# A residual block on 8 cores: which engine copies the second layer's sums out of PSUM

## The chip, the cores and the metric

One Trainium2 chip, 8 cores, one program on all of them. Each core computes 32 of the 256 output channels for all 32 images; the cores don't exchange data. The metric is the device time of the slowest core in microseconds. Before the change it is 446.22 us, the median of 3 runs (444.98 to 447.47).

## The reference

A residual block of two layers on x, 32 images of 256 channels of 28 x 28 pixels, fp32. Both layers binarize their input and weights.

```python
a1 = binary_activation(x)                  # alpha * (sign((x - beta) / alpha) + beta)
out = batchnorm(conv3x3(a1, binarize_weight(w1)), g1, b1) + x
x1 = maxout(out, pos1, neg1)               # pos * relu(out) - neg * relu(-out)
a2 = binary_activation(x1)
out = batchnorm(conv3x3(a2, binarize_weight(w2)), g2, b2) + x1
return maxout(out, pos2, neg2)
```

The batch norms take mean and variance over all images and pixels of a channel, so each layer's convolution of every image has to be done before its first normalized value.

## The kernel before

The program has three phases. In the first (to about 270 us) each core computes the first layer's convolution for all 256 channels, since the second layer needs them all, and keeps the result of the 32 images as 16-bit integers in `conv`. In the second phase (about 270 to 422 us) one loop over m, written out by hand on each engine, normalizes image m, adds its input, takes the sign, and runs the second layer for the core's own 32 channels. Four images are a quad: their 4 x 32 output channels fill the 128 partitions. The third phase normalizes the second layer and stores the output.

The second phase in detail, for image m; every engine has its own sequence, and all order between engines is by semaphores:

- TensorE spreads the correction sums of the image into PSUM for either half of the channels (`spread`, L466), for the upper half after it has put the input x there by an fp32 matmul (`finish_input`, L515). It waits for `fin_used`, that is for the image before to have been read out of that bank.
- VectorE runs `larger_sign(m - 3)` (L956: the maximum of two sign tensors, 128 x 1568 fp16, both in SBUF), then `normalize(m, 0)` and `normalize(m, 1)` (L943: one half each, `conv` from SBUF and the spread sums from PSUM, result to `late`). Between these two stands what belongs to a quad, by the step (m - START) % QUAD, so that image 8 is the third of the first quad and image 12 that of the second: step 0 `own_branch` (L962), and `own_maxout` (L966, both inputs in SBUF) behind the second normalization; step 1 the copy of the channel sums (L977); step 2 `copy_z2` (L971); step 3 `add_upper` (L951) and `statistics2` (L994).
- GpSimd runs `add_input(m)` (L1170: the lower half of x added to `late`, 128 x 784 fp32, all in SBUF) once `normalize(m, 0)` is done, and in between the box sums of a quad (L1158, L1159, L1162).
- ScalarE runs `signs2(m)`, four activations per image (L704 and L706, once for each half). It waits for `q2_ready` of m - 1, that is for `larger_sign(m - 2)`, for `x_added` and `fin_used`. VectorE's `larger_sign(m)` waits for `signs_done`.
- TensorE's products of the second layer (`products2`, L543) are put in between, 18 units of 8 matmuls per quad, spread over the four images behind `m = START + 4 g`, the last two units in the next quad. `spread2(g)` (L554) adds the correction and signals `z2_done`. A quad's sums fill two of three PSUM banks in turn (`z2_bank`), and the products that begin a bank wait on `z2_copied` for the quad that had it before.

`copy_z2(g)` takes a quad's sums, 2 x (128 x 392) fp32, out of PSUM into `z2(g)`, a part of `conv` that is no longer needed. VectorE does it for quads 0 to 6 at m = 12, 16, ... 36 (step 2 of the next quad), and `statistics2(g)` reads the copy one image later. The last quad's sums are read for the statistics out of PSUM, and ScalarE copies them (L780), after it has waited for these statistics (`z2_stat`). START is 6, QUAD is 4, QUADS is 8.

Of the kernel before, what the change touches and what calls it, by code (L numbers as in the profile page):

```python
# [16 lines left out]
IMAGES, CHANNELS, SIDE = 32, 256, 28  # L17
# [6 lines left out]
TILE = ROWS * SIDE  # L24
QUAD = 128 // OWN
QUADS = IMAGES // QUAD
# [18 lines left out]
START = 6  # L45
# [9 lines left out]
AHEAD = 2  # L55

LAG = 3

W1_PARTS = 3

# [13 lines left out]
def binary_resnet_block(nc, x, w1, w2, params, ident16, rows16, const32, out):  # L74
    fp32, bf16, fp16, i16 = mybir.dt.float32, mybir.dt.bfloat16, mybir.dt.float16, mybir.dt.int16
    ACT = mybir.ActivationFunctionType
# [3 lines left out]
    with ctx:  # L80
# [3 lines left out]
        def sem(name):  # L84
            return ctx.enter_context(nc.semaphore(name))
# [84 lines left out]
        def z2(g):  # L170
            return conv[:, QUAD * g, :, :].rearrange("p o f -> p (o f)").bitcast(fp32)
# [7 lines left out]
        def inner(n):  # L179
            whole = q[:, n % Q_SLOTS, 0:HALVES * PLANE].rearrange("p (h a b) -> p h a b", h=HALVES, b=PAD_COLS)  # L180
            return whole[:, :, 1:SIDE + 1, COL0:COL0 + SIDE]
# [8 lines left out]
        def halves_of(n):  # L190

            return range(2 * (n - LAG), 2 * (n - LAG) + 2) if n >= LAG else range(0)

# [9 lines left out]
        def z2_bank(g, r):  # L203

            k = 2 * g + r
            if k == 2 * QUADS - 1:
                return prod[:, 1, 0, :]
            return prod[:, 2, k % 3, :] if k % 3 < 2 else term[:, 1, :]
# [21 lines left out]
        def upper_by_vector(m):  # L230

            return (m - START) % QUAD == QUAD - 1

        def chan_quad(n):

            return n // QUAD if n >= QUAD and n % QUAD == 1 else None
# [53 lines left out]
        z2_done = sem("z2_done")  # L290
        first_done = sem("first_done")
        z2_copied = sem("z2_copied")
# [80 lines left out]
        def _(pe):  # L373
# [186 lines left out]
            for n in range(IMAGES):  # L560
                if chan_quad(n) is not None:
                    channel_sums(0, chan_quad(n), n=n)
                if n == LAG:
                    pe.wait_ge(identb_loaded, 16)
# [68 lines left out]
        def _(act):  # L633
# [16 lines left out]
            def take_root(nth, to, of):  # L650
                act.wait_ge(var_ready, nth + 1)
                nc.scalar.activation(to, of, ACT.Sqrt).then_inc(root_ready, 1)

            def copy_place(nth):
                act.wait_ge(rows_turned, nth + 1)
                bank = term[:, 0 if nth == 1 else 1, :].bitcast(bf16)
                if nth == 1:
                    nc.scalar.activation(place2[:, :], bank[:, 0:128], ACT.Copy).then_inc(place_ready, 1)
                else:
                    whole, first = place[:, :, :, :].rearrange("p j o m -> p (j o m)"), HALVES * 128  # L660
                    if nth == 2:
                        nc.scalar.activation(whole[:, 0:first], prod[:, 2, 0, :].bitcast(bf16)[:, 0:first],
                                             ACT.Copy).then_inc(place_ready, 1)
                        act.wait_ge(rows_turned, nth + 2)
                        whole, bank = whole[:, first:], bank[:, first:]
                    nc.scalar.activation(whole, bank, ACT.Copy).then_inc(place_ready, 1)
# [10 lines left out]
            def square(n, o):  # L677
                act.wait_ge(stat_used, 2 * n + o + 1)
                nc.scalar.activation(z[:, o, :], z[:, o, :], ACT.Square,  # L679
                                     accum_out=zsq[:, o, n:n + 1]).then_inc(squared, 1)  # L680
# [8 lines left out]
            def signs2(m):  # L689

                slot = m % V_SLOTS
                if m == 0:
                    act.wait_ge(maxout_ready, 1)
                    act.wait_ge(group_done, GROUPS * IMAGES)
                if m >= Q_SLOTS:
                    act.wait_ge(q2_used, (m - Q_SLOTS) // QUAD + 1)
                if m >= 2:
                    act.wait_ge(q2_ready, m - 1)
                for o in (1, 0):
                    if o == 0:  # L700
                        act.wait_ge(x_added, m + 1)
                    else:
                        act.wait_ge(fin_used, 2 * m + 2)
                    nc.scalar.activation(inner(m)[:, o, :, :], late[:, slot, o, :].rearrange(rc, c=SIDE), ACT.Sign,  # L704
                                         bias=bias_sign[:, o:o + 1], scale=scale_pos[:, o:o + 1])
                    last = nc.scalar.activation(other_sign[:, m % 2, o * PIX:(o + 1) * PIX], late[:, slot, o, :],  # L706
                                                ACT.Sign, bias=bias_sign[:, o:o + 1], scale=scale_neg[:, o:o + 1])
                last.then_inc(signs_done, 1)

            act.dma_start(prm[:, :], params).then_inc(prm_loaded, 16)  # L710
            act.dma_start(c16[:, :], ident16).then_inc(c16_loaded, 16)
            act.dma_start(identb[:, :], rows16[:, 0:128].bitcast(bf16)).then_inc(identb_loaded, 16)
# [17 lines left out]
            for n in range(IMAGES):  # L730
                if chan_quad(n) is not None:
                    copy_channel_sums(chan_quad(n))
                if n == TURN2:
                    act.wait_ge(w2turned, 1)
                    act.wait_ge(maxout_ready, 1)
                    for h in range(HALVES):
# [3 lines left out]
                                             scale=flip[:, h:h + 1]).then_inc(w2_ready, 1)  # L740
                if n == LAG:
                    copy_place(0)
# [23 lines left out]
                for k in halves_of(n)[1:]:  # L766
                    square(k // 2, k % 2)
                if n == LAG:
                    take_root(1, root[:, 0:1], t[0][:, 0:1])
# [3 lines left out]
            take_root(2, root, t[0])  # L773
            copy_place(2)

            for m in range(IMAGES):
                signs2(m)
            act.wait_ge(z2_stat, QUADS)
            for r in range(2):
                last = nc.scalar.activation(z2(QUADS - 1)[:, TILE * r:TILE * r + TILE], z2_bank(QUADS - 1, r)[:, 0:TILE],  # L780
                                            ACT.Copy)
            last.then_inc(z2_copied, 1)
            take_root(3, root[:, 0:1], t[0][:, 0:1])
            act.wait_ge(final_ready, 1)
            for g in range(QUADS):
# [7 lines left out]
                last = nc.scalar.activation(bend_to, bend_in, ACT.Relu, bias=bias2)  # L793
                if g not in LINE_BY_POOL:
                    last = nc.scalar.activation(line_to, bend_in, ACT.Identity, bias=linbias2, scale=lin2)
# [3 lines left out]
        def _(dve):  # L799
            ts, tt, stt = nc.vector.tensor_scalar, nc.vector.tensor_tensor, nc.vector.scalar_tensor_tensor  # L800
            copy = nc.vector.tensor_copy
# [152 lines left out]
            def larger_sign(m):  # L954
                dve.wait_ge(signs_done, m + 1)
                tt(inner(m), inner(m), other_sign[:, m % 2, :].rearrange("p (o r c) -> p o r c", o=HALVES, c=SIDE),  # L956
                   ALU.max).then_inc(q2_ready, 1)

            def own_branch(g):
                for j in range(QUAD):  # L960
                    dve.wait_ge(own_moved[j], 16 * (g + 1))
                ts(spare(g, 0), x1(g), 0.0, own_bend, ALU.max, ALU.mult).then_inc(straight_ready, 1)  # L962

            def own_maxout(g):
                dve.wait_ge(straight_ready, g + 1)
                stt(x1(g), x1(g), own_neg, spare(g, 0), ALU.mult, ALU.add).then_inc(x1_ready, 1)  # L966

            def copy_z2(g):
                dve.wait_ge(z2_done, g + 1)
                for r in range(2):  # L970
                    last = copy(z2(g)[:, TILE * r:TILE * r + TILE], z2_bank(g, r)[:, 0:TILE])  # L971
                last.then_inc(z2_copied, 1)

            def copy_channel_sums2(g):
                dve.wait_ge(chan_done, QUADS + g + 1)
                dve.wait_ge(box_ready, QUADS + g)
                copy(vert[:, 0:BAND], term[:, 0, 0:BAND]).then_inc(chan_copied, 1)  # L977
# [96 lines left out]
            for m in range(IMAGES + 3 * QUAD):  # L1074
                g, step = (m - START) // QUAD, (m - START) % QUAD
                if 0 <= m - 3 < IMAGES:
                    larger_sign(m - 3)
                if m < IMAGES:
                    normalize(m, 0)
                if step == 0 and 0 <= g < QUADS:  # L1080
                    own_branch(g)
                if step == 1 and 0 <= g < QUADS:
                    copy_channel_sums2(g)
                    if g == QUADS - 1:
                        last_box_sums()
                if step == 2 and 0 <= g - 1 < QUADS - 1:
                    copy_z2(g - 1)
                if m < IMAGES and upper_by_vector(m):
                    add_upper(m)
                if step == 3 and 0 <= g - 1 < QUADS and m < IMAGES:  # L1090
                    statistics2(g - 1)
                if m < IMAGES:
                    if upper_by_vector(m):
                        dve.wait_ge(upper_added, m // QUAD + 1)
                    normalize(m, 1)
                if step == 0 and 0 <= g < QUADS:
                    own_maxout(g)
                if step == 3 and 0 <= g - 1 < QUADS and m >= IMAGES:
                    statistics2(g - 1)
            norm_coefficients2()  # L1100
            ts(diagonal, ident32, scale2, None, ALU.mult).then_inc(diagonal_ready, 1)
            for k in range(QUADS + AHEAD):
                if k < len(ON_VECTOR):
                    g = ON_VECTOR[k]
# [3 lines left out]
                if k >= AHEAD:  # L1108
                    g = k - AHEAD
# [156 lines left out]
```

## Time and profile before

| what | value |
|---|---|
| median of 3 runs | 446.22 us (444.98 to 447.47) |
| the profiled execution | 446.06 us |
| its span, slowest core (core 2) | 444.3 us |
| spans of the 8 cores | 440.4 to 444.3 us |
| busy share of the span: TensorE, VectorE, ScalarE, GpSimd | 85%, 90%, 77%, 33% |
| busy us of the same | 377.3, 400.1, 341.9, 145.3 |
| copies in question (L971) | 14, of 0.55 us each, from 320.5 to 416.7 us |

The time of an execution is its span and 1.8 us around it. The profile is of the slowest core, and times in it count from the span's start. Engines are named PE (TensorE's matmuls), PEld (its weight loads), DVE (VectorE), ACT (ScalarE) and POOL (GpSimd). Busy is the time from an instruction's start to its end, whatever the engine did in it; instructions of one engine overlap a little, so the distance from one start to the next is shorter than a duration. In a timeline neighbouring equal instructions are merged, with their count behind the x, and square brackets give the idle time of the engine before them and what ended it. PEclk is the granted clock of TensorE as a share of 2.4 GHz.

### The profile page before, as it was taken

The numbers are of one execution on the slowest core, as the hardware profiler recorded it, in microseconds if no ns is written. First come the engines' busy times: TensorE is split into PE (matmuls) and PEld (weight loads), VectorE is DVE, ScalarE is ACT, GpSimd is POOL, SyncE is SP. The second block draws the span as 40 slices with busy tenths as digits, with TensorE's granted clock in tenths as the row PEclk, the third lists the DMA queues.
The fourth block names the chain that finished last, engine by engine and source line by source line (L and its number), as shares of the span: only waits on it lengthen the run. The fifth ranks groups of instructions, "written<-read, shape, count | busy, mean of one in ns | idle before, by whom it ended". The sixth has DMA issues, their size and how long they took to land. (4 is left out here: it accounts for less than half of the span.)

```text
span 444.3 us, 8401 instructions; the slowest of 8 cores (440.4 to 444.3 us)
## 1 busy us (share of the span) xinstructions
PE 377.3 (85%) x3281; PEld 188.4 (42%) x3281; DVE 400.1 (90%) x630; ACT 341.9 (77%) x430; POOL 145.3 (33%) x137
## 2 busy tenths in 40 slices
PE   0199699999999999999999834889998899888963
PEld 0155355545555455555555412234444344344531
DVE  4579998989989899898998987599999999999786
ACT  1988778788888888888875655889889789789155
POOL 7001204431040310403104004437566475576022
PEclk9999899999999999999999955589999999999968
DMA  7977242424324243242060002776867768651006
GB/s 206 337 206 253 72 147 74 145 75 145 114 104 147 74 145 123 95 146 72 2 215 4 0 1 81 244 214 192 250 180 221 212 179 238 215 151 29 3 37 253
DMA packets 18279, 62.22 MB, mean 140 GB/s; under 512 B 2624, under 2 KB 3008, under 8 KB 18112
## 3 DMA queue, kind: packets, MB, share of 16 engines
q1 hardware_dynamic: 17664, 61.45, 43.5%
q8 instruction: 26, 0.43, 0.4%
q10 hardware_dynamic: 576, 0.24, 0.2%
q14 instruction: 13, 0.11, 0.1%
HBM read 55.26 MB, written 3.21 MB: 132 GB/s over the span
## 5 line engine op out<-in xcount | busy, mean ns | idle before, releaser
L500 PE MATMUL prod<-q,w1t 128*128 128x392 f16 (+3 forms) x1152 | 205.1, 332 | 0.9 <-ACT w1t L726 0.6
L500 PEld LDWEIGHTS prod<-q,w1t 128*128 128x128 f16 x1152 | 107.7, 98 | 85.3 <-issue 14.6
L1170 POOL TENSOR_TENSOR late<-late,xs 128x784 f32<-128x784 f32 x32 | 61.3, 1914 | 71.9 <-DVE late L943 71.4
L704 ACT ACTIVATE q<-late,small 128x784 f16<-128x784 f32 x64 | 66.2, 1035 | 18.8 <-DVE q L956 10.6
L674 ACT ACTIVATE late<-prod 128x784 int16<-128x784 f32 x64 | 52.7, 823 | 28.1 <-PE prod L500 28.0
L943 DVE SCALAR_TENSOR_TENSOR late<-conv,small,prod 128x784 f32<-128x784 int16 x64 | 64.9, 1020 | 8.2 <-PE prod L466 8.1
L906 DVE TENSOR_TENSOR conv<-conv,late 128x1568 int16<-128x1568 int16 x64 | 66.7, 1041 | 0.1
L913 DVE SCALAR_TENSOR_TENSOR late<-conv,term 128x784 f32<-128x784 int16 x60 | 57.9, 965 | 9.5 <-PE term L466 7.9
L706 ACT ACTIVATE w1t<-late,small 128x784 f16<-128x784 f32 x64 | 65.8, 1028 | 0.0
L1151 POOL TENSOR_TENSOR vert<-sums 128x420 f16<-128x420 f16 x8 | 7.3, 910 | 178.2 <-ACT sums L686 178.2
L898 DVE SCALAR_TENSOR_TENSOR late<-late,prod 128x784 int16<-128x784 int16 x64 | 61.8, 965 | 3.9 <-ACT late L674 3.9
L679 ACT ACTIVATE late<-late 128x784 f32<-128x784 f32 x64 | 54.4, 850 | 3.4 <-DVE late L913 3.4
L642 ACT ACTIVATE q<-xs,small 128x1568 f16<-128x1568 f32 x32 | 54.0, 1686 | 0.4 <-DMA xs<-x 0.4
L515 PE MATMUL prod<-xs,c 128*128 128x392 f32 x96 | 43.7, 584 | 11.0 <-DVE late L943 10.9
L956 DVE TENSOR_TENSOR q<-q,w1t 128x1568 f16<-128x1568 f16 x32 | 40.1, 1253 | 0.7 <-ACT w1t L706 0.7
L543 PE MATMUL prod<-q,w2t 128*32 128x378 f16 (+3 forms) x792 | 37.7, 327 | 2.2 <-DVE conv L971 2.2
L674 ACT ACTIVATE conv<-prod 128x784 int16<-128x784 f32 x32 | 26.4, 824 | 16.1 <-PE prod L500 16.1
L898 DVE SCALAR_TENSOR_TENSOR conv<-conv,prod 128x784 int16<-128x784 int16 x32 | 30.9, 966 | 0.5 <-ACT conv L674 0.4
L515 PEld LDWEIGHTS prod<-xs,c 128*128 128x128 f32 x96 | 18.6, 215 | 28.4 <-DVE late L943 19.9
L466 PE MATMUL prod<-box,place 64*128 64x392 f16 x136 | 24.1, 365 | 7.5 <-DVE late L943 6.0
L543 PEld LDWEIGHTS prod<-q,w2t 128*32 128x32 f16 x792 | 19.1, 96 | 15.1 <-issue 3.9
L466 PE MATMUL term<-box,place 64*128 64x392 f16 x120 | 20.7, 341 | 3.5 <-DVE late L913 3.5
(164 smaller groups left out, 356.1 us busy)
## 6 DMA issues: line engine op xcount, KB each, us to landing
xs<-x SPq DMA_DIRECT2D x32, 784.0 KB, 4.4
xs<-x SPq DMA_DIRECT2D x64, 392.0 KB, 4.4
conv<-late SPq DMA_DIRECT2D x32, 98.0 KB, 4.2
out<-conv SPq DMA_DIRECT2D x8, 392.0 KB, 2.6
conv<-w SPq DMA_DIRECT2D x6, 384.0 KB, 8.9
conv<-w SPq DMA_DIRECT2D x1, 1152.0 KB, 17.3
c<-const ACTq DMA_DIRECT2D x1, 128.0 KB, 10.8
masks<-rows SPq DMA_DIRECT2D x1, 98.0 KB, 16.6
```

The source lines that it names most:

```text
L500: last = nc.tensor.matmul(prod[:, i, r, 0:TILE].rearrange(rc, c=SIDE)[:, part[0], part[1]], w1c[:, GROUP_CHUNKS * i + c, :], window(n, h, ...
L515: nc.tensor.matmul(prod[:, 1, r, 0:TILE], ident32, xs[:, m % X_SLOTS, 1, TILE * r:TILE * r + TILE], start=True, stop=False)
L543: last = nc.tensor.matmul(z2_bank(g, r)[OWN * j:OWN * j + OWN, 0:TILE].rearrange(rc, c=SIDE)[:, part[0], part[1]], w2t[:, h, tap, :], wind ...
L674: nc.scalar.activation(to.rearrange("p (r c) -> p r c", r=2), prod[:, i, :, 0:TILE], ACT.Copy, scale=1.0 / PACK).then_inc(upper_ready, 1)
L679: nc.scalar.activation(z[:, o, :], z[:, o, :], ACT.Square, accum_out=zsq[:, o, n:n + 1]).then_inc(squared, 1)
L704: nc.scalar.activation(inner(m)[:, o, :, :], late[:, slot, o, :].rearrange(rc, c=SIDE), ACT.Sign, bias=bias_sign[:, o:o + 1], scale=scale_ ...
L706: last = nc.scalar.activation(other_sign[:, m % 2, o * PIX:(o + 1) * PIX], late[:, slot, o, :], ACT.Sign, bias=bias_sign[:, o:o + 1], scal ...
L898: stt(to.rearrange("p (r c) -> p r c", r=2), up.rearrange("p (r c) -> p r c", r=2), -PACK, prod[:, i, :, 0:TILE], ALU.mult, ALU.add).then_ ...
L906: tt(whole, whole, hl[:, n % 2, i - 1, :, :].rearrange("p o f -> p (o f)"), ALU.add).then_inc(ready, 1)
L913: stt(z[:, o, :].rearrange("p (r c) -> p r c", r=2), conv[:, n, o, :].rearrange("p (r c) -> p r c", r=2), 1.0, bank[:, :, 0:TILE], ALU.mul ...
L943: stt(late[:, slot, o, :].rearrange("p (r c) -> p r c", r=2), conv[:, m, o, :].rearrange("p (r c) -> p r c", r=2), scale[:, o:o + 1], prod ...
L1170: tt(late[:, slot, 0, :], late[:, slot, 0, :], xs[:, m % X_SLOTS, 0, :], ALU.add).then_inc(x_added, 1)
```

## The change

ScalarE gets `copy_z2`, and VectorE loses it. In ScalarE's sequence the copy of quad g stands ahead of the signs of image 10 + 4 g (g = 0 to 5); the copy of quad 6 comes after the last image's signs, and that of quad 7 after the wait for the statistics, as before. The instruction is an activation with the function Copy, two per quad, as ScalarE used for quad 7. The semaphores are the same: wait for `z2_done`, signal `z2_copied`. VectorE's statistics stay where they are and wait for `z2_copied`. The number of copies and their sizes don't change.

```diff
+Z2_AT = START + QUAD
@@ ScalarE
+            def copy_z2(g):
+                for r in range(2):
+                    last = nc.scalar.activation(z2(g)[:, TILE * r:TILE * r + TILE], z2_bank(g, r)[:, 0:TILE], ACT.Copy)
+                last.then_inc(z2_copied, 1)
+
...
-            for m in range(IMAGES):
-                signs2(m)
+            for m in range(IMAGES + QUAD):
+                g = (m - Z2_AT) // QUAD
+                if (m - Z2_AT) % QUAD == 0 and 0 <= g < QUADS - 1:
+                    act.wait_ge(z2_done, g + 1)
+                    copy_z2(g)
+                if m < IMAGES:
+                    signs2(m)
             act.wait_ge(z2_stat, QUADS)
-            for r in range(2):
-                last = nc.scalar.activation(z2(QUADS - 1)[:, TILE * r:TILE * r + TILE], z2_bank(QUADS - 1, r)[:, 0:TILE],
-                                            ACT.Copy)
-            last.then_inc(z2_copied, 1)
+            copy_z2(QUADS - 1)
@@ VectorE
-            def copy_z2(g):
-                dve.wait_ge(z2_done, g + 1)
-                for r in range(2):
-                    last = copy(z2(g)[:, TILE * r:TILE * r + TILE], z2_bank(g, r)[:, 0:TILE])
-                last.then_inc(z2_copied, 1)
...
-                if step == 2 and 0 <= g - 1 < QUADS - 1:
-                    copy_z2(g - 1)
```

## Rows read from the trace of the kernel before

**Rows 1.** The page: span, and busy us, share and instructions of each engine.

```profile
span 444.3 us, 8401 instructions; the slowest of 8 cores (440.4 to 444.3 us)
...
PE 377.3 (85%) x3281; PEld 188.4 (42%) x3281; DVE 400.1 (90%) x630; ACT 341.9 (77%) x430; POOL 145.3 (33%) x137
```

**Rows 2.** Busy us by stretches: length, then PE, PEld, DVE, ACT, POOL.

```profile
302.75:306.58 3.83, 3.83 (x69) 1.74 (x72) 3.83 (x4) 3.83 (x5) 2.64 (x2) 1.00 0.79 241
319.57:323.40 3.83, 3.83 (x68) 1.73 (x70) 3.83 (x6) 3.83 (x5) 2.64 (x2) 1.00 0.80 207
...
319.57:337.29 17.72, 15.84 (x224) 7.32 (x222) 17.72 (x22) 15.29 (x17) 10.95 (x7) 1.00 0.70 206
```

**Rows 3.** The chain that ended last: start, us on it, what.

```profile
408.21 0.96 DVE conv L971 x2
```

**Rows 4.** The copies' line: duration in ns, least, median and most.

```profile
L971 DVE COPY conv<-prod x10: 550/553/561, 320.5 to 416.7; 128x392 f32<-128x392 f32 x10
```

**Rows 5.** Timeline of VectorE: start, us, line, operation, what it writes and reads.

```profile
302.75 1.96 DVE L943 SCALAR_TENSOR_TENSOR late<-conv,small,prod 128x784 f32<-128x784 int16 x2
304.63 2.03 DVE L956 TENSOR_TENSOR q<-q,w1t 128x1568 f16<-128x1568 f16 x1
...
319.57 1.02 DVE L943 SCALAR_TENSOR_TENSOR late<-conv,small,prod 128x784 f32<-128x784 int16 x1
320.51 1.03 DVE L971 COPY conv<-prod 128x392 f32<-128x392 f32 x2
321.46 1.02 DVE L943 SCALAR_TENSOR_TENSOR late<-conv,small,prod 128x784 f32<-128x784 int16 x1
322.40 1.08 DVE L956 TENSOR_TENSOR q<-q,w1t 128x1568 f16<-128x1568 f16 x1
...
401.83 1.70 DVE L966 SCALAR_TENSOR_TENSOR conv<-conv,prm 128x784 f32<-128x784 f32 x1
...
412.17 0.98 DVE L956 TENSOR_TENSOR q<-q,w1t 128x1568 f16<-128x1568 f16 x1 [0.66 <-ACT w1t L706]
```

**Rows 6.** Timeline of GpSimd in the same stretches.

```profile
303.94 1.89 POOL L1170 TENSOR_TENSOR late<-late,xs 128x784 f32<-128x784 f32 x1 [1.95 <-DVE late L943]
305.77 1.59 POOL L1158 TENSOR_TENSOR hor<-vert 128x392 f16<-128x392 f16 x1
...
320.76 1.88 POOL L1170 TENSOR_TENSOR late<-late,xs 128x784 f32<-128x784 f32 x1 [1.95 <-DVE late L943]
322.60 1.58 POOL L1158 TENSOR_TENSOR hor<-vert 128x392 f16<-128x392 f16 x1
...
400.60 2.10 POOL L1170 TENSOR_TENSOR late<-late,xs 128x784 f32<-128x784 f32 x1 [1.94 <-DVE late L943]
```

**Rows 7.** Timeline of ScalarE: image 30's first signs, the last signs, last copies.

```profile
404.50 1.05 ACT L704 ACTIVATE q<-late,small 128x784 f16<-128x784 f32 x1 [1.09 <-issue]
...
411.11 1.03 ACT L706 ACTIVATE w1t<-late,small 128x784 f16<-128x784 f32 x1
422.01 0.50 ACT L780 ACTIVATE conv<-term 128x392 f32<-128x392 f32 x1 [9.87 <-DVE zst L994]
422.40 0.49 ACT L780 ACTIVATE conv<-prod 128x392 f32<-128x392 f32 x1
```

**Rows 8.** Timeline of TensorE at image 12, at quad 5's sums, and the end.

```profile
319.85 0.34 PE L466 MATMUL prod<-box,place 64*128 64x392 f16 x2
...
401.84 0.33 PE L554 MATMUL term<-box,place 64*128 64x392 f16 x1
...
409.22 3.12 PE L543 MATMUL prod<-q,w2t 128*32 128x392 f16 x72 [2.21 <-DVE conv L971]
412.16 2.31 PE L452 MATMUL term<-q,sel 128*32 128x420 f16 x48
...
421.03 0.34 PE L554 MATMUL prod<-box,place 64*128 64x392 f16 x1
```

**Rows 9.** Stretches at the end of the phase: granted clock is the first number after POOL's.

```profile
422.00:424.00 2.00, 0.38 (x2) 0.30 (x2) 1.41 (x6) 0.89 (x2) 0.00 (x0) 1.00 0.00 0
424.00:426.00 2.00, 0.00 (x0) 0.00 (x0) 1.48 (x12) 0.20 (x1) 0.00 (x0) 0.66 0.00 0
```

## The prediction

> **What bounds the kernel now.** I read the views in this order: the page, the busy time by stretches, the chain of waits, then the timelines of VectorE, GpSimd, ScalarE and TensorE side by side.
>
> The page has VectorE as the busiest engine, 90% of the span against 77% for ScalarE [rows 1]. A quad of the second phase takes 17.72 us, and VectorE is busy for all 17.72 of it, ScalarE for 15.29 and TensorE for 15.84 [rows 2]. So the first reading is simple: VectorE sets the pace, the change takes work from it, and ScalarE has 2.4 us free per quad. The second reading has to ask what VectorE's busy time is made of. The larger-sign operation (L956) takes between 0.98 and 2.03 us for one and the same shape [rows 5]. A duration that differs so for equal work holds a wait inside it, and the profile books that wait as busy.
>
> The wait can be read by laying VectorE's rows beside GpSimd's [rows 5, 6]. L956 at 322.40 lasts to 323.48; the GpSimd addition L1170 began at 320.76 and ended at 322.64; the difference is 0.84. L956 at 304.63 lasts to 306.66, and L1170 ended at 305.83: 0.83. L966 at 401.83 lasts to 403.53, L1170 ended at 402.70: 0.83. Three operations, asked for between 0.2 and 1.2 us before the GpSimd operation ended, all end 0.83 or 0.84 after it. VectorE's operations with two inputs in SBUF stand still while GpSimd's addition runs, and then need about 0.83. The normalizations (L943) and the copies in question (L971) lie beside the same additions and keep their 1.02 and 0.55 [rows 4, 5]: they read PSUM.
>
> GpSimd's addition itself is released by the first half's normalization of the same image: that starts at 319.57 and the addition at 320.76, 1.19 later; at 302.75 and 303.94 it is 1.19 again [rows 5, 6]. So from the start of an image's first normalization to the end of the next L956 there is a path of 1.19 + 1.88 + 0.83 = 3.90 us on which no copy out of PSUM lies.
>
> **The change, step by step.**
>
> (1) Five of the copies, quads 0 to 4. Each quad's two copies stand on VectorE between the two normalizations of the quad's third image, and cost 2 x 0.48 = 0.96 us in VectorE's order (the chain of waits gives 0.96 for such a pair) [rows 3, 4]. VectorE's own order there is 0.95 normalization, 0.96 copies, 0.95 normalization: 2.85 to the request of L956. Without the copies the request comes at 1.9, but L956 cannot begin before GpSimd's addition ends at 3.07. So I expect L956 to be longer by what the copies were: 1.08 becomes 2.03, and the quad keeps its 17.7.
>
> The trace holds this experiment already. Image 8 is the third image of the first quad, where there is nothing to copy yet. From 302.75 VectorE has its two normalizations and at once L956, of 2.03 us, and the next image starts at 306.58. Image 12 has the two copies between the same operations, L956 is 1.08, and the next image starts at 323.40. Both stretches are 3.83 us, one with 4 VectorE instructions and one with 6 [rows 2, 5]. The copies' cost is therefore 0 per quad, covered by the GpSimd addition. If that cover were gone the five would be worth 5 x 0.96 = 4.8. I take 0, since the nearest row is the same place in the same loop.
>
> By the Trainium skill (page "SBUF — State Buffer", section "SBUF: two separate sides") VectorE and GpSimd share one pair of SBUF ports under an exclusive lock, which whoever starts first holds for the whole instruction, and a VectorE operation with two SBUF inputs wants it. That speaks against the gain of this change; by it the sum stays at 446, and by adding up busy time it would be 441. [...]
>
> (2) What stands late next at that place is TensorE: image 12's second normalization could move from 321.46 to 320.51, and the matmuls it reads (L466) end at 320.19 [rows 8], so it is not held. Nothing else was waiting for it: GpSimd waits for the first half only, and ScalarE reaches this image's signs after L956 anyway.
>
> (3) The same copies on ScalarE. The last quad's copies show the price: starts at 422.01 and 422.40, 0.49 for the last, 0.88 in all [rows 7]. The other bound is VectorE's 0.96 to 1.03. They go ahead of the signs of image 10, 14 and so on, and before that image ScalarE sits idle for 1.09 us, since its signs wait for L956 of two images earlier (row 404.50; it recurs in each quad) [rows 7]. Both bounds fit. The sums are there: the last matmul of quad 5 (L554) ends at 402.2, ScalarE is free at 403.4 [rows 7, 8], so the new wait on z2_done holds nobody; queued behind it are the signs of that image alone. Cost 0. If the copies took 0.4 more than the opening, only the last two images' signs would carry it to the end, 0.4 once, since in the middle of the phase VectorE takes an image's signs one whole image later and never stands idle for them [rows 2]. TensorE's waits on z2_copied are met sooner than now.
>
> (4) The sixth copy, at 408.21, is on the chain that ended last: TensorE stood 2.2 us for it, and went on at 409.22 [rows 3, 8]. After the change that wait is gone, and TensorE does its 72 matmuls from 407.0, not 409.2. But its channel sums after them need L956 of the last image, which starts at 412.17 and ends at 413.15 [rows 5]. That one waits for ScalarE's last signs, 411.11 + 1.03 = 412.14 [rows 7], and these are 8 operations in a row from 404.50, which L956 of image 28 released: nothing on this path moves by (1). The second half of the channel sums starts now at about 412.16 + 2.31 / 2 = 413.31 [rows 8], afterwards at 413.17. Gain 0.1, and 1.9 us of TensorE's idle time merely moves from 407 to 411. VectorE's L956 of image 30 comes sooner, and then VectorE waits for the last one.
>
> (5) The seventh copy moves to ScalarE, which has been idle since 412.14. TensorE works without a break from 412.16 to 421.37 [rows 8], nothing on that way reads the copy, and the statistics of quad 6 can only come sooner: 0. Quad 7's copy stays where it was. No DMA is moved, and neither queue of SyncE or GpSimd is passed.
>
> Sum: the profiled execution took 446.06 us, 444.3 of span and 1.8 around it; its time is 0.16 below the median of the three runs, 446.22. 446.06 - 0 - 0.1 = 446.0.
>
> **The rivals.**
>
> Full gain: the lock is not what holds L956 after the change, and VectorE's order sets the pace. Five pairs of copies at 0.96 and the 0.1: 446.06 - 4.9 = 441.2. For it speaks that VectorE has no idle time in all of the phase; against it the equal stretches [rows 2].
>
> Part of the gain: the meeting of L956 and L1170 slips in some quads, as the order of GpSimd's queue settles otherwise once the second normalization comes sooner. Half of 4.8: 443.6. Against it: image 8 was followed by the same GpSimd operations at the same distances [rows 6].
>
> Slower, GpSimd goes first: after the change L956 waits from 1.2 us before L1170 ends, and GpSimd's next operation, L1158, is queued as L1170 ends (322.60). If GpSimd took the ports for it, L956 would wait for it as well. L1158 ends 0.7 to 0.8 after L956 has given way (323.48 to 324.18), so 0.8 in each of five quads: 446.06 + 4.0 = 450.1. It decides at the moment when L1170 ends. Against it: at 305.83 the same three met, with VectorE waiting 1.2 us, and VectorE went first; L1158 was the one that stretched, to 1.59 [rows 5, 6].
>
> Slower, TensorE's clock: with the idle time at 411.3 to 413.2 the granted clock could fall before the last quad's products, 414.47 to 421.37 [rows 8], and at 1.2 instead of 2.4 GHz these 6.9 us would be twice as long: 452.9. Against it: the 2.2 us of idle time at 407 left the clock at full speed, and it was lowered only from 424 to 426, after TensorE had done almost nothing since 421.37 [rows 9].
>
> **How the numbers follow.** No change to speak of: 0.83. Full gain: 0.05. Part: 0.05. GpSimd first: 0.04. Clock: 0.03. A measurement of this kernel can tell about 0.5%, 2.2 us, from no change. Of the part of the gain most lies beyond that, so faster 0.09; the two slower cases lie beyond, 0.07; same 0.84. The three runs lie within 445.0 to 447.5, and the median after can lie as far; the range is 444.2 to 447.6, and leaves out the cases of more than 2 us, 0.17 in all. The unknown costs (0.4 on ScalarE, 0.1 at the end) are within it.
>
> **What would show it.** Right: VectorE's busy time over a quad stays 17.7, with 20 instructions instead of 22; one L956 in four is 2.0 us where it was 1.08; the opening of 1.09 on ScalarE shrinks to some 0.2 with two operations of 0.49 in it; TensorE's wait of 2.2 us for the copy is gone, and a wait of about 1.9 us for L956 appears at 411.3. Wrong: quads of 16.8 us (full gain), L1158 ending before L956 (GpSimd first), a granted clock of 0.5 ahead of 421, or idle time of VectorE for signs in the middle of the phase.

## The result and the profile after

The changed kernel takes 447.81 us (median of 20 runs, 446.29 to 448.91), the kernel before 446.14 us (median of 20, 444.98 to 447.47). The ratio is 1.0034, with a 95% interval of 1.0023 to 1.0044: slower by 1.5 us, where I had forecast no change. 447.81 lies just above the range. With 20 runs of each the interval is 0.1% to either side, where the prediction had counted on 0.5%.

The page of the changed kernel, against [rows 1]:

```profile
span 445.0 us, 8401 instructions; the slowest of 8 cores (442.2 to 445.0 us)
...
PE 376.0 (85%) x3281; PEld 187.8 (42%) x3281; DVE 398.5 (90%) x616; ACT 346.8 (78%) x444; POOL 145.1 (33%) x137
```

14 instructions have gone from VectorE to ScalarE. On the slowest core of each, ScalarE's busy time rises by 4.9 us and VectorE's falls by 1.6 only, though 14 copies of 0.55 us left it. The stretches from image 12's first normalization on, on core 4, against [rows 2]:

```profile
318.88:322.70 3.82, 3.82 (x68) 1.75 (x70) 3.82 (x4) 3.82 (x5) 2.63 (x2) 1.00 0.82 244
318.88:336.58 17.70, 15.84 (x224) 7.32 (x222) 17.70 (x20) 16.04 (x19) 10.93 (x7) 1.00 0.71 201
```

The quad takes 17.70 us as before, with 20 instructions of VectorE instead of 22. VectorE's timeline of image 28 shows where the 0.96 us went, and the next line the last larger sign (line numbers have moved: L952 is the normalization, L965 the larger sign), against [rows 5]:

```profile
389.69 1.96 DVE L952 SCALAR_TENSOR_TENSOR late<-conv,small,prod 128x784 f32<-128x784 int16 x2
391.57 2.03 DVE L965 TENSOR_TENSOR q<-q,w1t 128x1568 f16<-128x1568 f16 x1
...
411.48 0.97 DVE L965 TENSOR_TENSOR q<-q,w1t 128x1568 f16<-128x1568 f16 x1 [1.48 <-ACT w1t L708]
```

The larger sign is 2.03 us long where it was 1.08. ScalarE does the copies in its old opening, of which 0.32 us are left, against [rows 7]:

```profile
402.62 0.47 ACT L714 ACTIVATE conv<-prod 128x392 f32<-128x392 f32 x1
402.99 0.48 ACT L714 ACTIVATE conv<-term 128x392 f32<-128x392 f32 x1
403.80 1.05 ACT L706 ACTIVATE q<-late,small 128x784 f16<-128x784 f32 x1 [0.32 <-issue]
```

So up to here the changed kernel does what was forecast. The end of the phase doesn't. TensorE's timeline on core 4, against [rows 8]:

```profile
403.19 6.06 PE L545 MATMUL prod<-q,w2t 128*32 128x392 f16 x144
409.11 1.25 PE L454 MATMUL term<-q,sel 128*32 128x420 f16 x24
412.51 1.25 PE L454 MATMUL term<-q,sel 128*32 128x420 f16 x24 [2.15 <-DVE q L965]
413.70 0.41 PE L556 MATMUL prod<-box,place 64*128 64x392 f16 x2
414.03 4.67 PE L545 MATMUL term<-q,w2t 128*32 128x392 f16 x72
418.53 1.17 PE L545 MATMUL prod<-q,w2t 128*32 128x392 f16 x24
```

144 products go through without the wait for the copy, and the idle time now stands ahead of the second half of the channel sums, 2.15 us. Behind it the 72 products take 4.67 us; before the change they took 3.12 on core 2:

```profile
414.40 0.34 PE L554 MATMUL prod<-box,place 64*128 64x392 f16 x2
414.67 3.12 PE L543 MATMUL term<-q,w2t 128*32 128x392 f16 x72
```

The stretches of core 4 of the changed kernel give the granted clock (the first number after GpSimd's):

```profile
411.00:413.00 2.00, 0.49 (x12) 0.33 (x16) 1.51 (x2) 0.45 (x1) 0.00 (x0) 1.00 0.00 0
413.00:414.00 1.00, 1.00 (x22) 0.31 (x10) 0.97 (x2) 0.00 (x0) 0.00 (x0) 0.92 0.00 0
414.00:415.00 1.00, 1.00 (x18) 0.50 (x20) 0.96 (x4) 0.86 (x2) 0.00 (x0) 0.50 0.06 16
...
418.00:419.00 1.00, 1.00 (x32) 0.63 (x24) 0.00 (x0) 0.00 (x0) 0.00 (x0) 1.00 0.00 0
```

It falls to 1.2 GHz shortly before 414, over 1 us after TensorE had resumed, and is back at 2.4 GHz by 418. The last statistics, core 2 of the kernel before and core 4 of the changed one:

```profile
421.40 0.57 DVE L994 BATCH_NORM_STATS2 zst<-prod 128x6 f32<-128x392 f32 x1 [1.73 <-PE prod L554]
```

```profile
422.31 0.57 DVE L997 BATCH_NORM_STATS2 zst<-prod 128x6 f32<-128x392 f32 x1 [1.73 <-PE prod L556]
```

From the start of the last larger sign to the last statistics it is 10.83 us (411.48 to 422.31), where the kernel before has 9.23 (412.17 to 421.40). Of the difference of 1.60 us the 72 products are 1.55. The same row reads 4.38 to 4.67 us on six cores and 3.11 on cores 3 and 7, whose clock stayed up. Before the change none of the eight fell.

### The profile page after: what moved, and what is told of

Read it like the earlier page. It is cut to its first block and busy times, and to the rows that moved or that the text cites. A ratio compares the mean times of both kernels' runs of the same rounds, so it can differ in the third digit from the quotient of the medians.

```text
span 445.0 us, 8401 instructions; the slowest of 8 cores (442.2 to 445.0 us)
## 1 busy us (share of the span) xinstructions
PE 376.0 (85%) x3281; PEld 187.8 (42%) x3281; DVE 398.5 (90%) x616; ACT 346.8 (78%) x444; POOL 145.1 (33%) x137
## 5 line engine op out<-in xcount | busy, mean ns | idle before, releaser
L952 DVE SCALAR_TENSOR_TENSOR late<-conv,small,prod 128x784 f32<-128x784 int16 x64 | 64.5, 1020 | 6.6 <-PE prod L468 6.4
L517 PE MATMUL prod<-xs,c 128*128 128x392 f32 x96 | 42.5, 570 | 11.0 <-DVE late L952 10.9
L965 DVE TENSOR_TENSOR q<-q,w1t 128x1568 f16<-128x1568 f16 x32 | 45.5, 1421 | 1.6 <-ACT w1t L708 1.6
```

The lines of the kernel that those rows point to most:

```text
L517: nc.tensor.matmul(prod[:, 1, r, 0:TILE], ident32, xs[:, m % X_SLOTS, 1, TILE * r:TILE * r + TILE], start=True, stop=False)
L952: stt(late[:, slot, o, :].rearrange("p (r c) -> p r c", r=2), conv[:, m, o, :].rearrange("p (r c) -> p r c", r=2), scale[:, o:o + 1], prod ...
```

## The experiments

The theory after the result: moving the five steady copies is worth nothing, since they stood in the shade of GpSimd's addition (port theory), and the whole loss is the clock behind the moved idle time (clock theory). The rivals: each copy on ScalarE costs a little; or the larger sign is long for a reason that has nothing to do with GpSimd.

The ratio behind each time is to the kernel before, run in the same round, with its 95% interval; the medians of the kernel before in these rounds lie between 445.6 and 446.6 us. Where no core is named, the rows are of the slowest core. The long row is that of the 72 products at 4.2 us or more in place of 3.1; it is counted over the eight cores of the profiled execution.

**e1_fill.** The changed kernel, the idle time filled with matmuls that nobody reads.

```diff
+                if step == 0 and g == QUADS - 1:
+                    pe.wait_ge(fin_used, 2 * IMAGES)
+                    for k in range(40):
+                        nc.tensor.matmul(prod[32 * (k % 4):32 * (k % 4) + 32, 0, 1, 0:BAND],
+                                         sel2[:, 0, 0:SEL_COLS], q[:, (QUAD * g) % Q_SLOTS, 0:BAND],
+                                         start=True, stop=True, skip_group_check=True)
                 if step == 0 and 0 <= g < QUADS:
                     channel_sums(1, g, (1, 3))
```

> The changed kernel with 40 matmuls whose result nobody reads, put between the two halves of the last quad's channel sums, where TensorE stood idle for 2.15 us. Clock theory (the idle time there lowered TensorE's clock for the last quad's products): the 72 matmuls behind the channel sums take 3.1 us again and not 4.7, the granted clock stays at full speed from 411 to 420 on all cores, and the time goes back to that of the kernel before, 446.1 (ratio 1.000). Rival, the time was lost by the copies on ScalarE or a wait they made: 447.8 as after the change (ratio 1.0034), or more if the 40 matmuls delay the second half of the sums.

Measured: 446.27 us, 0.9997 (0.9986 to 1.0009). TensorE's timeline, where L614 is the filling:

```profile
410.80 1.95 PE L614 MATMUL prod<-q,sel 128*32 128x420 f16 x40
413.13 1.25 PE L454 MATMUL term<-q,sel 128*32 128x420 f16 x24 [0.39 <-DVE q L971]
...
414.59 3.11 PE L545 MATMUL term<-q,w2t 128*32 128x392 f16 x72
```

The row of 72 products is 3.11 us on all eight cores. The copies are all on ScalarE, and the loss is gone.

**e2_held.** The changed kernel, with the old idle place partly restored by a wait and no work added.

```diff
                         pe.wait_ge(z2_copied, g - 1 + r)
+                    if tap == TAP_ORDER[0] and r == 1 and g == QUADS - 2:
+                        pe.wait_ge(q2_ready, IMAGES - 2)
```

> The changed kernel, but quad 6's products of the second bank also wait for the larger signs of image 29, as the copy on VectorE made them wait before. No work is added. Clock theory: the 2.2 us of idle time are split into some 1.2 us ahead of these products and some 0.6 us ahead of the second half of the channel sums, no core's clock falls before 421, time 446.1 (1.000). Rival (the loss lies with the copies on ScalarE): 447.8 (1.0034).

Measured: 446.18 us, 0.9995 (0.9984 to 1.0006). The idle time is 1.35 and 0.67 us, and the 72 products behind either take 3.12 us or less on every core:

```profile
407.31 3.11 PE L547 MATMUL prod<-q,w2t 128*32 128x392 f16 x72 [1.35 <-DVE q L967]
410.23 1.26 PE L454 MATMUL term<-q,sel 128*32 128x420 f16 x24
412.16 1.25 PE L454 MATMUL term<-q,sel 128*32 128x420 f16 x24 [0.67 <-DVE q L967]
```

A wait makes the changed kernel faster here, by some 1.7 us (0.9995 against 1.0034).

**e3_only5** and **e4_not5.** The change taken apart: quad 5's copy alone on ScalarE, or all others and not it.

The first fence is e3_only5 against the kernel before, the second e4_not5 against the changed kernel.

```diff
+Z2_AT = START + QUAD
...
+                if m == Z2_AT + QUAD * 5:
+                    act.wait_ge(z2_done, 6)
+                    for r in range(2):
+                        last = nc.scalar.activation(z2(5)[:, TILE * r:TILE * r + TILE], z2_bank(5, r)[:, 0:TILE],
+                                                    ACT.Copy)
+                    last.then_inc(z2_copied, 1)
                 signs2(m)
...
-                if step == 2 and 0 <= g - 1 < QUADS - 1:
+                if step == 2 and 0 <= g - 1 < QUADS - 1 and g - 1 != 5:
                     copy_z2(g - 1)
```

```diff
-                if (m - Z2_AT) % QUAD == 0 and 0 <= g < QUADS - 1:
+                if (m - Z2_AT) % QUAD == 0 and 0 <= g < QUADS - 1 and g != 5:
...
+                if step == 2 and g - 1 == 5:
+                    copy_z2(g - 1)
```

> The kernel before with only quad 5's copy moved to ScalarE (the one that TensorE waited for); quads 0 to 4 and 6 stay on VectorE. Clock theory: this one part carries the whole loss, 447.7 (1.0034), with a lowered clock around 412 to 416 on most cores and a quad of 17.7 us in the middle of the phase. Rival (each copy on ScalarE costs a little): about a sixth of the loss, 446.4 (1.0006).

> The changed kernel with quad 5's copy left on VectorE, six of seven moved. Clock theory: 446.1 (1.000), full clock to 421, TensorE waits 2.2 us for quad 5's copy at 407 as before. Port theory says the same for the steady part: the five copies moved gain nothing, quads of 17.7 us. Rival (each copy on ScalarE costs a little): five sixths of the loss, 447.5 (1.0029). Rival (moved copies do gain in the steady part and the clock hid it): under 446.

Measured: e3_only5 448.12 us, 1.0044 (1.0031 to 1.0058), with the long row on seven of eight cores; e4_not5 446.28 us, 0.9997 (0.9984 to 1.0011), with it on none. One copy of seven carries the whole loss, six carry nothing, neither loss nor gain. TensorE's rows of e3_only5 (core 2), then the old idle place in e4_not5:

```profile
413.04 1.42 PE L454 MATMUL term<-q,sel 128*32 128x420 f16 x24 [2.15 <-DVE q L964]
...
414.83 4.34 PE L545 MATMUL term<-q,w2t 128*32 128x392 f16 x72
```

```profile
409.64 3.13 PE L545 MATMUL prod<-q,w2t 128*32 128x392 f16 x72 [2.20 <-DVE conv L980]
```

**f1_stats.** If the place between the normalizations has 1.17 us of shade and the copies have left it, something else of VectorE's can stand there.

```diff
-                if step == 3 and 0 <= g - 1 < QUADS and m < IMAGES:
+                if step == 2 and 0 <= g - 1 < QUADS and m < IMAGES:
                     statistics2(g - 1)
```

> The changed kernel with the statistics of quads 0 to 4 (two bn_stats, 0.95 us on VectorE) moved from the fourth image of a quad, behind add_upper, to the third, between the two normalizations, where the copies stood before. Port theory: there 0.95 us of VectorE's work is hidden behind GpSimd's addition, so that L956 is 1.08 us again instead of 2.03, and the fourth image is shorter by 0.9: quads of 16.8 us instead of 17.7, 5 x 0.9 = 4.5 us, 443.3 with the lowered clock at the end (ratio 0.9937 to 0.990 without it). Rival (VectorE's busy time is work, and L956 is long for another reason than GpSimd): the order of the same operations changes nothing, 447.8 (1.0034).

Measured: 442.01 us, 0.989 (0.9876 to 0.9905), faster than both kernels. VectorE's timeline of one image, and GpSimd's addition beside it:

```profile
370.25 1.02 DVE L952 SCALAR_TENSOR_TENSOR late<-conv,small,prod 128x784 f32<-128x784 int16 x1
371.20 1.02 DVE L997 BATCH_NORM_STATS2 zst<-conv 128x6 f32<-128x392 f32 x2
372.14 1.01 DVE L952 SCALAR_TENSOR_TENSOR late<-conv,small,prod 128x784 f32<-128x784 int16 x1
373.07 1.08 DVE L965 TENSOR_TENSOR q<-q,w1t 128x1568 f16<-128x1568 f16 x1
374.08 1.02 DVE L952 SCALAR_TENSOR_TENSOR late<-conv,small,prod 128x784 f32<-128x784 int16 x1
...
387.08 1.02 DVE L952 SCALAR_TENSOR_TENSOR late<-conv,small,prod 128x784 f32<-128x784 int16 x1
```

```profile
371.44 1.88 POOL L1171 TENSOR_TENSOR late<-late,xs 128x784 f32<-128x784 f32 x1 [1.94 <-DVE late L952]
```

370.25 to 374.08 is 3.83 us, the same as with nothing there and the same as with the copies there; the larger sign is 1.08 again and ends 0.83 after the addition. The quad is 370.25 to 387.08, 16.83 us. The time came out 1.3 us lower than I expected for a lowered clock, since the clock didn't fall, though the idle time was there:

```profile
409.03 1.25 PE L454 MATMUL term<-q,sel 128*32 128x420 f16 x24 [2.13 <-DVE q L965]
...
410.48 3.11 PE L545 MATMUL term<-q,w2t 128*32 128x392 f16 x72
```

**f2_stats_fill.** f1_stats with the 40 matmuls of e1_fill.

> The same as f1_stats, with the 40 idle-time matmuls of e1_fill too. Port and clock theory together: 4.5 us below the kernel before, 441.6 (0.990), full clock to the end of the last quad's products. If only the port theory holds: 443.3 (0.9937).

Measured: 441.72 us, 0.9889 (0.9867 to 0.9911). No difference from f1_stats can be told; there was no lowered clock left to repair.

**g1_nocover_dve** and **g2_nocover_act.** The shade taken away, with the copies on VectorE or on ScalarE. In the images 8, 12, ... 28 both leave the input out of 756 of the 784 columns of the lower half, so their output is not that of the block.

```diff
+                n = SIDE if m % QUAD == 0 and m > START else PIX
-                tt(late[:, slot, 0, :], late[:, slot, 0, :], xs[:, m % X_SLOTS, 0, :], ALU.add).then_inc(x_added, 1)
+                tt(late[:, slot, 0, 0:n], late[:, slot, 0, 0:n], xs[:, m % X_SLOTS, 0, 0:n], ALU.add).then_inc(x_added, 1)
```

> The kernel before (copies on VectorE), with GpSimd's addition cut to 28 of 784 columns for the images 8, 12, ... 28, so that it no longer lies beside the next L956; the input is left out of the other columns. It is the pair of g2. Port theory: after the short addition GpSimd's box sums (L1158, L1159) come sooner and end about 3.1 us after the normalization began, L956 is asked for at 2.85 and still waits for them: little gain, 0 to 2 us (0.996 to 1.000). Rival (L956 is long for a reason of its own): 446.1.

> The changed kernel (copies on ScalarE) with the same cut of GpSimd's addition. Port theory: L956 of these images is asked for 1.9 us after the normalization began and waits no longer for the addition, at most for the first box sum to about 2.3: its 2.03 us become about 1.0 to 1.5, each of 6 quads is shorter by 0.6 to 0.9, and the time is 3.5 to 5 us below 447.8: 443 to 444.3 (0.993 to 0.996), below g1 by 3 us or so. Rival (L956 is long for a reason of its own): 447.8 (1.0034).

Measured: g1 442.85 us, 0.9916 (0.9895 to 0.9936), and g2 438.74 us, 0.982 (0.9802 to 0.9838). The pair is 4.1 us apart: without the long addition the same move of the copies does gain, about five times the 0.84 us by which the third image of a quad is shorter in g2 (2.99 us) than in g1 (3.83). In g1 the larger sign of the third image is still 1.07, held by the box sum behind the short addition (L1159 ends at 373.46, the larger sign at 374.29: 0.83). In g2 it is asked for 0.95 us earlier, ahead of that box sum, and is 1.18, since it meets only the first box sum:

```profile
372.58 0.88 POOL L1159 TENSOR_TENSOR sums<-vert,masks 128x392 f16<-128x392 f16 x1
```

```profile
373.22 1.07 DVE L956 TENSOR_TENSOR q<-q,w1t 128x1568 f16<-128x1568 f16 x1
```

```profile
367.62 1.96 DVE L952 SCALAR_TENSOR_TENSOR late<-conv,small,prod 128x784 f32<-128x784 int16 x2
369.50 1.18 DVE L965 TENSOR_TENSOR q<-q,w1t 128x1568 f16<-128x1568 f16 x1
370.61 1.02 DVE L952 SCALAR_TENSOR_TENSOR late<-conv,small,prod 128x784 f32<-128x784 int16 x1
```

The first fence is GpSimd's timeline of g1, the second VectorE's of g1, the third VectorE's of g2: image to image 2.99 us (367.62 to 370.61). Both kernels were faster than I expected, g1 by 1.5 us and g2 by over 4: with GpSimd ahead of its work, its box sum L1162 no longer stands in the way of the next image's larger sign, which is 1.06 to 1.09 there and was 1.56, and in g2 no core's clock fell.

**f3_before_stats.** The same move of the statistics in the kernel before, with the copies still in the place.

> The kernel before, copies on VectorE, with the statistics of quads 0 to 4 moved between the same two normalizations too, behind the copies. Port theory: of the 1.17 us that are hidden there the copies take 0.96, so 0.2 of the statistics is hidden and 0.75 lengthens the third image, while the fourth is 0.9 shorter: -0.15 x 5 = -0.7 us, 445.4 (0.998). Rival (moving the statistics is worth 0.9 per quad whatever stands there): as f1_stats, 441.7 to 442 (0.990).

Measured: 447.06 us, 1.0019 (1.0006 to 1.0031), a miss of the expectation by 1.7 us. The rival is refuted; my sum had left out who comes next on GpSimd. The larger sign and GpSimd's operations, on core 0:

```profile
377.37 1.65 DVE L956 TENSOR_TENSOR q<-q,w1t 128x1568 f16<-128x1568 f16 x1
```

```profile
374.67 1.88 POOL L1170 TENSOR_TENSOR late<-late,xs 128x784 f32<-128x784 f32 x1 [1.94 <-DVE late L943]
376.51 0.84 POOL L1158 TENSOR_TENSOR hor<-vert 128x392 f16<-128x392 f16 x1
377.31 0.87 POOL L1159 TENSOR_TENSOR sums<-vert,masks 128x392 f16<-128x392 f16 x1
```

Asked for at 377.37, it finds the addition over (376.55) and the first box sum too (377.35), but the second begun 0.06 us before, and ends at 379.02, 0.84 after that one. The third image is 1.6 us longer and the fourth 1.4 shorter. So the place holds the copies or the statistics at no cost, not both, and it was free only because the change had emptied it.

**h1_early, h2_stats_q4, h3_stats_q03.** Why did f1_stats keep its clock with 2.13 us of idle time? h1 fills the earlier wait of 1.1 us; h2 and h3 move the statistics of quad 4 alone, or of quads 0 to 3.

The first fence is h1 against the changed kernel, the second h2; h3 has `g - 1 < 4` in its first line and `g - 1 == 4` in the other.

```diff
+                if m == IMAGES - 2:
+                    for k in range(20):
+                        nc.tensor.matmul(prod[32 * (k % 4):32 * (k % 4) + 32, 2, 0, 0:BAND],
+                                         sel2[:, 0, 0:SEL_COLS], q[:, (QUAD * g) % Q_SLOTS, 0:BAND],
+                                         start=True, stop=True, skip_group_check=True)
                 if m < IMAGES:
                     finish_spread(m, 1)
```

```diff
+                if step == 2 and 0 <= g - 1 < QUADS and m < IMAGES and g - 1 == 4:
+                    statistics2(g - 1)
-                if step == 3 and 0 <= g - 1 < QUADS and m < IMAGES:
+                if step == 3 and 0 <= g - 1 < QUADS and m < IMAGES and g - 1 != 4:
                     statistics2(g - 1)
```

> f1_stats left TensorE idle for 2.13 us at the same place as the changed kernel and kept its full clock, so idle time at that place alone doesn't explain the lowered clock. This run is the changed kernel with 20 matmuls whose result nobody reads some 13 us ahead of it, in the wait of 1.1 us before image 30's upper half (f1_stats has only 0.3 us idle there). The 2.15 us stay. Theory A (idle time earlier counts as well): full clock to 421 on most cores, 446.2 (1.000). Theory B (the last idle time decides, and f1_stats was spared by when it came): lowered clock as after the change, 447.8 (1.0034).

> The changed kernel with the statistics of quad 4 alone between the normalizations of image 28, those of quads 0 to 3 where they were. From image 28 on it is f1_stats, before that the changed kernel. The port theory gives one shorter quad, 0.9. Theory A: the idle time of 1.1 us ahead of image 30 is 0.3, the clock holds, 446.1 - 0.9 = 445.2 (0.998). Theory B (only when the idle time comes): lowered clock, 446.9 (1.0014).

> The changed kernel with the statistics of quads 0 to 3 between the normalizations, those of quad 4 where they were. Port theory: four shorter quads, 3.6. Theory A: the last stretch is that of the changed kernel, so the clock falls on most cores for the last quad's products: 447.8 - 3.6 = 444.2 (0.9955). If the clock holds (time of the idle stretch decides, or more of what lies before it): 442.6 (0.992).

Measured: h1 447.07 us, 1.0027 (1.0012 to 1.0041), long row on six cores; h2 444.85 us, 0.9972 (0.9959 to 0.9985), on none; h3 443.41 us, 0.9933 (0.9917 to 0.995), on six. h2 gains about its 0.9 us and h3 0.8 us more than theory A gave, so the quads are shorter as forecast; the profiles say which kept the clock. h2 and h3 came out as theory A had it (earlier idle time counts as well), but in h1 the clock fell although the earlier wait was filled, so theory A, as I had put it, falls. h1's rows on core 2, with the filling (L611):

```profile
396.80 1.06 PE L611 MATMUL prod<-q,sel 128*32 128x420 f16 x20
...
413.15 1.31 PE L454 MATMUL term<-q,sel 128*32 128x420 f16 x24 [2.15 <-DVE q L970]
...
414.84 4.45 PE L545 MATMUL term<-q,w2t 128*32 128x392 f16 x72
```

What h2 and f1_stats had in common was that the idle time read 2.10 to 2.13 us on their 16 cores, and 2.15 or 2.16 on the 32 cores of the four kernels whose clock fell on 25. The last three runs vary the length.

**i1_stats_late, i2_fill8, i3_before_late.** One VectorE copy of 0.5 us that nobody reads ahead of the last larger sign of f1_stats; 8 matmuls instead of 40 in e1_fill; the same copy ahead of quad 5's in the kernel before.

The first fence is i1, in `larger_sign`; the second i3.

```diff
                 dve.wait_ge(signs_done, m + 1)
+                if m == IMAGES - 1:
+                    copy(z2(QUADS - 1)[:, 0:TILE], prod[:, 0, 0, 0:TILE])
```

```diff
+                if step == 2 and g - 1 == 5:
+                    copy(z2(QUADS - 1)[:, 0:TILE], prod[:, 0, 0, 0:TILE])
```

> f1_stats with one VectorE copy of 0.5 us, whose result nobody reads, ahead of the last larger sign, so that TensorE's idle time ahead of the channel sums is about 2.6 us and not 2.10 to 2.13. So far the clock fell on 25 of 32 cores where that idle time was 2.15 us and on none of 16 where it was 2.09 to 2.13. If the length of the idle time decides: the clock falls on most cores, the 72 matmuls take 4.3 to 4.8 us and not 3.1, time 442.0 + 0.5 + 1.5 = 444.0 (0.9945). If what lies before it decides (f1_stats has the statistics of quad 4 elsewhere): full clock, 442.5 (0.991).

> The changed kernel with 8 matmuls whose result nobody reads at the start of the idle time, so that about 1.76 us of the 2.15 are left. If the length decides: full clock on all cores, 446.1 (1.000). If what lies before the idle time decides: the clock falls on most cores, 447.8 (1.0034).

> The kernel before with one VectorE copy of 0.5 us, whose result nobody reads, ahead of quad 5's copy, so that TensorE's idle time at 407 is about 2.7 us and not 2.2. The channel sums come about 0.4 us later for it. If the length decides at that place too: the clock falls on most cores for the 72 matmuls behind it, 446.1 + 0.4 + 1.5 = 448.0 (1.004). If idle time at that place does no harm: 446.5 (1.001).

Measured: i1 441.73 us, 0.991 (0.9891 to 0.9929), long row on two of eight cores at 2.56 to 2.59 us of idle time; i2 445.46 us, 0.9995 (0.9982 to 1.0008), on one of eight at 1.8 us, so that 8 idle matmuls took back the loss as 40 had; i3 446.55 us, 1.0023 (1.0011 to 1.0036), on four of eight at 2.7 us. Two cores of i1, first core 0, then core 2:

```profile
405.45 1.25 PE L454 MATMUL term<-q,sel 128*32 128x420 f16 x24 [2.56 <-DVE q L967]
406.90 4.78 PE L545 MATMUL term<-q,w2t 128*32 128x392 f16 x72
```

```profile
409.23 1.25 PE L454 MATMUL term<-q,sel 128*32 128x420 f16 x24 [2.58 <-DVE q L967]
410.68 3.11 PE L545 MATMUL term<-q,w2t 128*32 128x392 f16 x72
```

Same program, same idle time, and the clock fell on one and held on the other. The sharp edge between 2.13 and 2.15 us was not the rule: 2.58 was mostly harmless, and 1.8 us cost a core of i2 (its row is 4.79 us). i3 shows the old place is no refuge either (core 3):

```profile
407.85 4.72 PE L543 MATMUL prod<-q,w2t 128*32 128x392 f16 x72 [2.66 <-DVE conv L971]
```

## Why the prediction was wrong

Point by point, by its own steps:

- **(1) The steady copies: as forecast.** 17.70 us per quad, larger sign 2.03 us, no gain. e4_not5 measures six moved copies at 0.9997. That GpSimd is the cause is shown from two sides: with the cause cut (g1, g2) the move gains 4.1 us, and f1_stats fills the shade and takes 1.1% off the kernel before. On the slowest core of the kernel before, the changed one, f1_stats, g1, g2 and f3, the larger signs that met a GpSimd operation ended 0.82 to 0.85 us after it, and those that met none took 0.96 to 0.98. The Trainium skill (page "SBUF — State Buffer", section "Who interferes with whom") has a VectorE instruction with two SBUF inputs contend with a GpSimd instruction that reads SBUF, and the one that issues second block. By that the third image could not become shorter, and the rows of f1_stats, g1 and f3 agree: the larger sign ends 0.83 or 0.84 us after the GpSimd operation that it met.
- **(2), (3) and (5): as forecast.** The two copies lie within 0.85 us on ScalarE, its opening shrinks from 1.09 to 0.32 (forecast: 0.2), and VectorE never stood idle for signs in the middle of the phase. The rival by which ScalarE's copies cost something had no part (e1_fill, e4_not5).
- **(4) The sixth copy: this is the step that failed.** Its first half held: the wait of 2.2 us went, the products ran through, and the idle time came up ahead of the second half of the sums, 2.15 us where 1.9 was forecast. From the last larger sign's start to the next spread sums it is 2.22 us, 2.23 before, so the gain of 0.1 was none. The half that failed is the sentence that the idle time "merely moves from 407 to 411", for which I booked nothing. Moved there, it lowered TensorE's clock on six of eight cores, which cost core 4 the 1.60 us and the kernel 1.5. e3_only5 puts the whole loss on this one copy, e1_fill and e2_held take it back.
- **The clock rival.** I had named the mechanism and its place, and then gave it 0.03, because 2.2 us of idle time at 407 had left the clock alone. That was one place in one execution, used as if it bounded the other. I also priced it wrongly: 6.9 us for the whole last quad at half speed, where the clock was back by 418 and the cost was 1.60 us. At this price its sum is 446.06 + 1.6 = 447.7 us, and 447.81 was measured.
- **Full gain, part of the gain, GpSimd first:** none came. L1159 and L1160 of the changed kernel, GpSimd's box sums, end behind the larger sign as before.

What stays open: what decides on a core whether the clock falls. Idle time of 2.15 us at the new place cost 25 of 32 cores, 2.1 us there none of 16, 2.6 us two of 8, 1.8 us one of 8, 1.7 us none of 8 (g2); at the old place 2.7 us cost four of 8, 2.2 us none of 16 (the kernel before and e4_not5), and 1.6 to 1.7 us none of 16 (f3_before_stats, g1). Neither the length nor earlier idle time (h1_early) orders these. What comes nearest is where quad 4's statistics stand, ahead of this idle time: moved (f1_stats, h2, i1) the clock fell on 2 of 24 cores at 2.1 to 2.6 us, not moved (the changed kernel, e3_only5, h1, h3) on 25 of 32 at 2.15 us; no run shows what in that keeps the clock. Only what was measured is claimed: with the idle time cut to 0.7 us at most there, no core of e1_fill or e2_held fell.

## What to carry to other kernels

Before taking work off the busiest engine, ask of its longest rows whether equal operations have equal durations; where they don't, the difference may be a wait, as it was here, and work that stands ahead of it is free as long as it fits: 0.96 us did, 1.9 us did not (f3_before_stats). An emptied place of that kind is worth something only when other work is put in (f1_stats, 442.0 us). And idle time of TensorE is not neutral when it moves: split it (e2_held) or fill it (e1_fill, i2_fill8), since a lowered clock is paid by the matmuls that come next.

## What the runs showed of the hardware that I had not expected

TensorE's granted clock fell to 1.2 GHz after idle stretches of 1.8 to 2.7 us between dense work, on some cores and not on others of the same execution. The row of 72 products grew by 1.1 to 1.7 us, as the clock fell earlier or later, but over all the rows from the end of the idle time to the next 24 products a fall cost 1.6 to 1.7 us every time (32 falls in seven runs: 6.0 to 6.1 us against 4.4, in i3_before_late 10.1 against 8.4). And a VectorE operation that comes too late for the gap between two GpSimd operations pays for the next one as well (f3_before_stats, asked for at 377.37, L1159 begun at 377.31): there 0.95 us more work ahead of it made the image 1.6 us longer.
